# Graph-attention layer with residual layernorm: node block 1 taken whole up to eight late j tiles, and the row sums of ten loads taken off TensorE

## The diff under test

Block 1's tiles 0 to 23 are now loaded whole (loads 32 to 55); only tiles 24 to 31 come in two halves (loads 56 to 63 and 64 to 71, 0.5 MB each). The sums of the second half of the columns, gathered so far in the banks of the first, are copied out by ScalarE (`keep_early`) and added back by a product with the identity in the last stage. r of block 1 is spread through one bank and kept in SBUF (`r_late`), and moved to PSUM for loads 38 to 63. GpSimd's share of the weights is gone: VectorE makes all 2048 columns in one operation, and ScalarE masks all 2048. For ten loads of block 0 (5, 7, ... 23) TensorE leaves the row-sum product out; ScalarE makes a copy of probs scaled by the factor of j (`scale_probs`), GpSimd adds it up in `den_sum` in four pieces of 512, and one product with ones brings that into the bank. The prologue makes all of Wh's first half before load 0, has more idle products, and moves the load of the weights to another queue.

```diff
-WARM = (5, 2)
+WARM = (5, 3, 3, 4)
+LATE = 8
+B_FROM = 2 * 32 - LATE
+C_FROM = B_FROM + LATE
+TOTAL = C_FROM + LATE
-SUM_BANKS = ((3, 4, 5), (0, 1, 2), (5, 6, 7))
+SUM_BANKS = ((4, 5, 6), (0, 1, 2), (3, 4, 5))
-PARTS = ((0, 0, 8), (0, 8, 8), (1, 0, 8), (2, 0, 4), (2, 4, 4))
+PARTS = ((0, 0, 8), (0, 8, 8), (1, 0, 8), (1, 8, 4), (1, 12, 4))
-TURN_AT = (33, 35, 49)
+TURN_AT = (34, 35, C_FROM + 1)
...
+R_AT = (15, 18, 21, 24)
+R_MOVE_AT = 38
+EARLY_AT = C_FROM + 2
+SUMMED = (5, 7, 9, 11, 13, 15, 17, 19, 21, 23)
...
# gpsimd: cap, find_edges and own_weights are removed
+            def add_scaled(k):
+                pool.wait_ge(scaled_ready, k + 1)
+                for c in range(QUARTERS):
+                    cols = slice(c * BANK, (c + 1) * BANK)
+                    if k > 1:
+                        pool.wait_ge(den_added, QUARTERS * (k - 2) + c + 1)
+                    pool.tensor_tensor(den_sum[:, cols], den_sum[:, cols], scaled[:, k % 2, cols], ALU.add)\
+                        .then_inc(den_added, 1)
...
# scalar
-                act.activation(dve_cols(mask[:, n % MASKS, :], n), dve_cols(ring[:, n % RING, :], n), ACT.Relu)\
+                act.activation(held(mask[:, n % MASKS, :], n), held(ring[:, n % RING, :], n), ACT.Relu)\
                    .then_inc(mask_ready, 1)
+            def scale_probs(k):
+                n = SUMMED[k]
+                act.wait_ge(probs_ready, n + 1)
...
+                act.activation(scaled[:, k % 2, :] if k else den_sum[:, :], probs[:, n % PROBS, :], ACT.Copy,
+                               scale=v[:, n, D:D + 1]).then_inc(scaled_ready, 1)
...
+            for n in range(1, TOTAL):
                 make_mask(n)
+                if n - MASKS + 1 in SUMMED:
+                    scale_probs(SUMMED.index(n - MASKS + 1))
...
# vector
+                dve.scalar_tensor_tensor(out=held(probs[:, n % PROBS, :], n),
+                                         in0=r_now.rearrange("p (c n) -> p c n", c=QUARTERS)[:, :, cols_of(n)],
+                                         scalar=q[:, tile_of(n):tile_of(n) + 1], in1=held(mask[:, n % MASKS, :], n),
+                                         op0=ALU.max, op1=ALU.min).then_inc(probs_ready, 1)
...
# tensor
+                for part in (DEN, LOW, HIGH):
+                    if part == DEN and n in SUMMED:
+                        continue
...
+                if n == A_LOADS - 2:
+                    pe.wait_ge(den_added, QUARTERS * (len(SUMMED) - 1))
+                    for c in range(QUARTERS):
+                        pe.matmul(ps[quarter(c), SUM_BANKS[0][DEN], :], ones[:, 0:SQUARE],
+                                  den_sum[:, c * BANK:(c + 1) * BANK], start=False, stop=False)
+                if n == EARLY_AT:
+                    for k, part in enumerate((DEN, LOW, HIGH)):
+                        pe.wait_ge(early_kept, k + 1)
+                        pe.matmul(ps[:, SUM_BANKS[2][part], BANK // 2:BANK], ident[:, :], early[:, part, :],
+                                  start=False, stop=False)
```

More of the change, by code:

```diff
@@ L41 @@
 Z_BANKS = (6, 7)
-OWN_BANKS = (4, 5)
-SPARE = (6, 7)
-PARTS = ((0, 0, 8), (0, 8, 8), (1, 0, 8), (2, 0, 4), (2, 4, 4))
+WH_BANKS = (4, 5)
+SPARE = 7
+IDLE = 6
+PARTS = ((0, 0, 8), (0, 8, 8), (1, 0, 8), (1, 8, 4), (1, 12, 4))
 TAIL = (3, 4)
-TURN_AT = (33, 35, 49)
[L51 to L64, removed]
+TURN_AT = (34, 35, C_FROM + 1)
+DIVIDE_AT = (36, 37, C_FROM + 2)
+ADD_H_AT = (38, 40, C_FROM + 3)
+EXP_AT = (40, 41, C_FROM + 6)
+ADD_EXP_AT = (39, 41, C_FROM + 4)
+AVERAGE_AT = (41, 43, C_FROM + 5)
+SQUARE_AT = (46, 48, TOTAL - 1)
+SUM_SQ_AT = (45, 47, TOTAL - 1)
+WH_AT = (1, 4)
+TURN_WH_AT = (3, 6)
 SUM_X_AT = 8
@@ L78, in gat_layer @@
     HALF = BLOCK // 2
-    assert 2 * D == P and 2 * SQUARE == D and N == BLOCKS * BLOCK and JT == A_LOADS == 2 * HALF_LOADS
+    assert 2 * D == P and 2 * SQUARE == D and N == BLOCKS * BLOCK and JT == A_LOADS
     with ExitStack() as ctx:
@@ L107, in gat_layer @@
         e_rows = sb("e_rows", [P, 2, BANK])
-        r_own = sb("r_own", [P, BANK])
+        r_late = sb("r_late", [P, BLOCK])
         x_sum = sb("x_sum", [P, 1])
-        x_copy = sb("x_copy", [P, N // 2], BF16)
+        scaled = sb("scaled", [P, 2, BLOCK])
+        den_sum = sb("den_sum", [P, BLOCK])
         x_sums = sb("x_sums", [P, P])
@@ L124, in by_part @@
         def by_part(name, *cols):
-            return [sb(f"{name}{p}", [P, tiles, *cols]) for p, (_, _, tiles) in enumerate(PARTS)]
+            of = [sb(f"{name}{p}", [P, tiles, *cols]) for p, (_, _, tiles) in enumerate(PARTS[:TAIL[0]])]
+            return of + [of[0][:, 0:4], of[0][:, 4:8]]
         den_s = by_part("den_s", SQUARE)
@@ L211, in landed, with tile_of, node_block, sums_at @@
         def landed(n):
[L213 to L229, removed]
+            return 16 * (n // RING + 1)
+        def tile_of(n):
+            return n if n < A_LOADS else n - A_LOADS if n < C_FROM else n - A_LOADS - LATE
+        def node_block(n):
+            return 0 if n < A_LOADS else 1
+        def sums_at(n):
+            return 0 if n < A_LOADS else 1 if n < C_FROM else 2
+        def cols_of(n):
+            return slice(0, BANK) if n < B_FROM else slice(0, BANK // 2) if n < C_FROM else slice(BANK // 2, BANK)
+        def held(t, n):
+            wide = cols_of(n).stop - cols_of(n).start
+            return t[:, 0:QUARTERS * wide].rearrange("p (c n) -> p c n", c=QUARTERS)
+        early = e_rows[:, :, :].rearrange("p h n -> p (h n)")[:, 0:3 * BANK // 2].rearrange("p (k n) -> p k n", k=3)
         def flat(t):
@@ L237, in x_cols @@
         def x_cols(p):
-            at = (sum(tiles for _, _, tiles in PARTS[:p])) * D
+            at = (PARTS[p][0] * TILES + PARTS[p][1]) * D
             return slice(at, at + PARTS[p][2] * D)
@@ L255, in _ @@
                 sp.wait_ge(mask_ready, masked(n - RING))
-                if RING < n < RING + B_FROM:
-                    sp.wait_ge(edges_ready, n - RING)
+                rows = adj[node_block(n), tile_of(n)]
                 if n < B_FROM:
[L259 to L265, removed]
+                    sp.dma_start(ring[:, n % RING, :], rows).then_inc(adj_landed[n % RING], 16)
+                else:
+                    sp.dma_start(held(ring[:, n % RING, :], n),
+                                 rows.rearrange("p (c n) -> p c n", c=QUARTERS)[:, :, cols_of(n)])\
+                        .then_inc(adj_landed[n % RING], 16)
             for p in range(len(PARTS)):
@@ L334, in scale @@
                     .then_inc(y_ready[p], 1)
+            def add_scaled(k):
[6 more added lines that the diff above has]
+                        .then_inc(den_added, 1)
             pool.wait_ge(small_ready, 1)
             pool.wait_ge(w_ready, 1)
[L338 to L360, removed]
+            pool.wait_ge(first_turned, 2)
+            weigh(slice(OWN, JH))
+            pool.wait_ge(wh_turned, 2)
+            weigh(slice(JH, JT))
+            for k in range(1, len(SUMMED)):
+                add_scaled(k)
+            pool.wait_ge(edgeless_ready, 1)
+            pool.wait_ge(xn_landed, 16)
+            extend_x(0)
+            extend_x(1)
+            centre(0)
+            centre(1)
+            scale(0)
+            scale(1)
+            extend_x(2)
+            centre(2)
+            pool.wait_ge(y_stored[0], 16)
             for p in TAIL:
                 extend_x(p)
+            scale(2)
         @block.scalar
         def _(act):
-            act.dma_start(weights_s[:, :], weights_in).then_inc(w_landed, 16)
             def make_first_mask(rest):
@@ L402, in _ @@
                .then_inc(q_ready, 1)
+            exp_rows(1)
             act.activation(v[:, :, D], gt[:, :, SQUARE // 2], ACT.Exp, bias=bias_w[:, :], scale=SLOPE)\
                .then_inc(w_ready, 1)
-            exp_rows(1)
             make_first_mask(1)
-            keep_r()
-            make_mask(1)
-            for n in range(2, TOTAL):
+            for n in range(1, TOTAL):
                 make_mask(n)
+                if n - MASKS + 1 in SUMMED:
+                    scale_probs(SUMMED.index(n - MASKS + 1))
                 if n == SUM_X_AT:
@@ L413, in _ @@
                     act.wait_ge(xt_landed[1], 16)
-                    act.activation(x_copy[:, :], xt_s[:, :], ACT.Copy, accum_out=x_sum[:, :]).then_inc(x_sum_ready, 1)
+                    act.activation(scaled[:, 1, :], xt_s[:, :], ACT.Copy, accum_out=x_sum[:, :]).then_inc(x_sum_ready, 1)
+                if n == EARLY_AT + MASKS - 1:
+                    keep_early()
+                for c in range(QUARTERS):
+                    if n == R_AT[c] + 2:
+                        keep_r(c)
+                if n == R_MOVE_AT:
+                    move_r()
                 if n == MEAN_AT + MASKS:
@@ L440, in weights @@
             def weights(n):
-                blk = block_of(n)
                 dve.wait_ge(mask_ready, masked(n))
@@ L444, in weights @@
                     dve.wait_ge(probs_used, n - PROBS + 1)
```

(113 more changed lines are left out.)

146 lines of the change are left out of this document (58 added, 88 removed).

## The program it belongs to

```python
def reference(x, adj, L0_gnn_W, L0_gnn_a):     # x 4096x64 f32, adj 4096x4096 int32 (0 or 1)
    Wh = h @ W                                  # h = x
    e = (Wh @ a1)[:, None] + (Wh @ a2)[None, :]
    e = leaky_relu(e, negative_slope=0.2)
    scores = where(adj > 0, e, -9e15)
    attention = softmax(scores, axis=1)
    h_prime = attention @ Wh
    return layernorm(x + elu(h_prime), axis=-1) # eps 1e-5, no scale and shift
```

## Where the time went without the edit

| | before |
|---|---|
| time, median of 3 | 211.0 us |
| the profiled execution | 210.97 us, span 209.2 us |
| busy: TensorE / VectorE / ScalarE / GpSimd | 190.0 / 166.5 / 121.1 / 104.5 us |
| chain that ended last, by engine | PE 53%, DVE 28%, issue 10%, POOL 4% |
| DMA, in block 0's loads and in block 1's halves | 417 to 426 GB/s, and about 348 GB/s |

### One profiled run, no edit

The page is one execution under the profiler, slowest core; times in us unless marked ns, Lnnn a source line. Parts: engine busy times, 40 slices in busy tenths (PEclk is TensorE's granted clock), DMA queues, the critical chain, the costliest instruction groups (busy, mean ns, idle before and its releaser), DMA issues.

```text
span 209.2 us, 5717 instructions
## 1 busy us (share of the span) xinstructions
PE 190.0 (91%) x2414; PEld 84.6 (40%) x2414; DVE 166.5 (80%) x200; ACT 121.1 (58%) x88; POOL 104.5 (50%) x123
## 2 busy tenths in 40 slices
PE   4959999999999999999999999899999999999900
PEld 4423423233332333323235554454565545556500
DVE  2268574998079977755879999999999999999494
ACT  2246581977238765555663567675776756953042
POOL 3004999999999999999721401015414001050040
PEclk9995899999999999999999999999999999999995
DMA  5999999999999999999999999999999999980001
GB/s 182 396 426 423 418 423 423 418 417 420 418 420 421 418 421 415 416 347 350 349 349 348 349 349 348 347 348 348 349 348 349 347 347 350 346 302 29 3 0 50
DMA packets 39865, 70.75 MB, mean 338 GB/s; under 512 B 1696, under 2 KB 34848, under 8 KB 35744
## 3 DMA queue, kind: packets, MB, share of 16 engines
q1 hardware_dynamic: 39696, 70.26, 92.9%
q10 hardware_dynamic: 144, 0.13, 0.2%
HBM read 69.34 MB, written 1.05 MB: 337 GB/s over the span
## 4 chain that ended last, share of the span: by engine, by line
PE 53%; DVE 28%; issue 10%; POOL 4%; DMA 2%; ACT 1%; DVEq 0%; POOLq 0%; ACTq 0%
PE ps L680 47%; DVE probs L449 19%; DMA weights_s<-in_weights 2%; PE ps L664 2%; PE ps L649 2%; POOL probs L305 1%; DVE h_s L496 1%; DVE xe_s L508 1%; DVE row_sum L513 1%; POOL edges L297 1%; POOL capped L289 1%; DVE xe_s L502 1%; DVE sq_sum L524 1%; PE ps L657 1%; DVE den_s L477 1%
## 5 line engine op out<-in xcount | busy, mean ns | idle before, releaser
L680 PE MATMUL ps<-probs,v 128*32 128x256 f32 (+1 forms) x2304 | 172.2, 454 | 3.1 <-DVE probs L449 2.6
L449 DVE SCALAR_TENSOR_TENSOR probs<-ps,q,mask 128x1024 f32<-128x1024 f32 (+1 forms) x95 | 132.9, 1448 | 10.3 <-PE ps L680 10.2
L377 ACT ACTIVATE mask<-ring 128x2048 bf16<-128x2048 int32 (+1 forms) x63 | 106.8, 1700 | 56.6 <-DVE probs L449 52.4
L680 PEld LDWEIGHTS ps<-probs,v 128*32 128x32 f32 x2304 | 75.4, 110 | 97.2 <-issue 49.1
L305 POOL TENSOR_TENSOR probs<-capped,edges 128x512 f32<-128x512 f32 x31 | 39.8, 1285 | 0.0
L289 POOL TENSOR_SCALAR capped<-r_own,q 128x512 f32<-128x512 f32 x31 | 21.9, 707 | 19.0 <-ACT r_own L387 16.3
L325 POOL TENSOR_TENSOR h_s<-xe_s,mean 128x512 f32<-128x512 f32 x3 | 3.1, 1043 | 34.2 <-DVE mean L515 34.2
L297 POOL TENSOR_SCALAR edges<-ring 128x512 f32<-128x512 int32 x31 | 19.0, 613 | 0.0
L316 POOL TENSOR_TENSOR xe_s<-edgeless,iso 128x512 f32<-128x512 f32 (+1 forms) x5 | 4.4, 871 | 27.3 <-DVE den L480 27.3
L330 POOL TENSOR_TENSOR rstd<-var,minus_half 128x8 f32<-128x8 f32 x3 | 5.0, 1651 | 14.6 <-DVE var L528 14.6
L391 ACT ACTIVATE exp_s<-h_s 128x512 f32<-128x512 f32 (+1 forms) x5 | 2.7, 535 | 10.0 <-DVE h_s L496 10.0
(11 more groups left out here) (72 smaller groups left out, 63.4 us busy)
## 6 DMA issues: line engine op xcount, KB each, us to landing
ring<-in_adj SPq DMA_DIRECT2D x66, 512.0 KB, 8.7
ring<-in_adj SPq DMA_DIRECT2D x31, 1024.0 KB, 12.2
xt_s<-in_xt SPq DMA_DIRECT2D x2, 512.0 KB, 5.0
xn_s<-in_xn SPq DMA_DIRECT2D x1, 1024.0 KB, 24.0
out<-h_s SPq DMA_DIRECT2D x3, 256.0 KB, 8.4
out<-h_s SPq DMA_DIRECT2D x2, 128.0 KB, 1.9
weights_s<-in_weights ACTq DMA_DIRECT2D x1, 129.0 KB, 4.7
```

The costliest lines, as they stand in the source:

```text
L377: act.activation(dve_cols(mask[:, n % MASKS, :], n), dve_cols(ring[:, n % RING, :], n), ACT.Relu)\
L449: made = dve.scalar_tensor_tensor(out=probs[:, n % PROBS, at:at + wide], in0=banks[:, R_BANK[blk] * BANK:R_BANK[blk] * BANK + wide], scala ...
L680: mm = pe.matmul(ps[quarter(c), SUM_BANKS[blk][part], 0:wide], v[:, jt, part * SQUARE:(part + 1) * SQUARE], probs[:, n % PROBS, at + c * w ...
```

## Timing with the edit

The kernel now needs 1.3% more time.

The changed kernel takes 213.66 us (median of 4, 213.58 to 214.14) against 211.33 us before on the same chips: a ratio of 1.0127, 95% interval 1.0086 to 1.0167. It is slower by 1.3%. The profiled executions have spans of 211.9 and 209.2 us. In 8 of the 40 runs of the kernel before that were made beside the experiments it took about 209 us instead of 211, and these runs are in the ratios given there.

What follows compares the result with a forecast made beforehand. ScalarE was to pace loads 8 to 26 of block 0, and TensorE and VectorE to bound block 1. -3 us from the start, +5 from ScalarE and -2 from block 1 meant about no change: 210.5 us, range 204.0 to 215.0.

Steps and rivals of the forecast that it cites:

- an earlier start: Start of block 0: without GpSimd's three operations and Wh's products ahead, load 4 begins near 30 us, not 33.25; 3 us gained.
- the offload is worth nothing: Block 0: the gain from ten row sums, 8.6 us of TensorE products, is eaten by ScalarE's masks and scaled copies.
- GpSimd's additions: Block 0: GpSimd's four additions for a scaled copy, at 1286 ns each, just fit.
- the price of ScalarE: Block 0, loads 8 to 26: ScalarE sets the pace at 2.87 us a load, 60 us in all; +5 us.
- a gain of 2: Block 1: TensorE needs 84 us, VectorE 88, as before; 86 expected, so 2 us gained.
- the tail is unchanged: Behind the last product: the tail stays at 11.5 us.
- The strongest way to the other side: Whole kernel: ScalarE's work fits beside the loads, the products' saving survives, TensorE's sum gives 203 us; no separate chance given.

## Review

### Why the prediction was wrong

I forecast 210.5 us, about no change, with chances of 0.42 for faster and 0.35 for slower; 213.66 us lies in the range (204 to 215) and on the less likely side of the two. The sum was -3 us from an earlier start, +5 from ScalarE, -2 from block 1 and nothing from the tail. By the marks in the trace, start and ScalarE together came to +0.5 instead of +2, block 1 to +1.3 instead of -2, and the tail to +0.9 instead of 0.

**What was right: the offload is worth nothing.** The prediction said that the ten row sums, 8.6 us of TensorE, would be eaten by ScalarE, which needs 2.87 us a load for masks and scaled copies. It is the main reason why this change brings no gain. ScalarE was busy for all of the time from 36 to 91 us. With the ten products put back on TensorE, and no copies, block 0 took 90.4 us from its first product to its last, exactly as with the offload (213.04 us in all); with the products left out and nothing in their place 86.6 us (208.83 us); with ScalarE's copies added to that, and GpSimd's additions still absent, 90.5 us (213.71 us). GpSimd's additions were rightly said to fit. That TensorE with all its products needs the same 90.4 us as ScalarE with its copies is a coincidence of this kernel.

**What was too dark: the price of ScalarE.** I booked 5 us of loss against 3 us of gain from the start, so load 31 ending 2 us later than before. It ended 0.5 us later. A shorter start is there (load 5 begins at 34.2 us instead of 36.5), and the ScalarE stretch costs 2.8 us instead of 5. I had put ScalarE's work on loads 8 to 26 at 60 us by adding up the lengths of its instructions; it took 57.2, since neighbours overlap by 0.1 us.

**What failed: the step on block 1 and the tail, "a gain of 2" and "the tail is unchanged".** I summed VectorE's instructions at the lengths they had before, 87.4 us (written as 88; the 12 us in it for the elu and layernorm steps stood in no row), and took 86. The products behind block 0 took 90.8 us where they had taken 89.5, and the tail 11.6 instead of 10.7. Against the 86 us the error is 4.8 us; as a change it is 3.3, because I had set the kernel before at 88 us by a row that leaves out the last of its products (it ends at 197.7 us, the products at 198.5). The tail adds 0.9. The main cause of the slowdown is that VectorE and GpSimd hold each other up, a term that the forecast put at nothing. The change keeps r of block 1 in SBUF for loads 32 to 37 and 64 to 71, just where GpSimd makes its residual adds and its last centring step. VectorE instructions are drawn out there: iso (a comparison on 8 columns) from 0.17 to 0.78 us, two divides from 0.68 to 1.78, two weights from 2.48 to 3.27. These add up to 3.6 us. In the tail a mean goes from 0.17 to 0.94 beside a step of part 2 that the change had moved there. With GpSimd's steps cut from 512 to 4 elements a row and every VectorE instruction kept, the products took 87.0 us (3.8 less), the tail 10.7 (0.9 less), and the kernel 208.91 us: 1.1% faster than before instead of 1.3% slower. The start and block 0 were the same in both to 0.2 us. VectorE waits for only 2.3 us between 104.6 and 200 us and so sets the pace, and each lengthening arrives at the end: with GpSimd's steps cut the products of load 42 begin 1.9 us earlier (137.1 instead of 139.0), and the last stage gives another 1.9. The 87.0 us, 2.5 less than before, also suggest that "a gain of 2" was about the right size for the layout by itself; but that run has next to no GpSimd steps and is a bound.

The Trainium skill states this in "SBUF — State Buffer", section "SBUF: two separate sides": a VectorE and a GpSimd instruction exclude each other for their whole length if VectorE's has two SBUF inputs and GpSimd's reads SBUF, or if VectorE's is in a two-port mode. The trace agrees: GpSimd's residual add takes 1.28 us beside weights with r in PSUM and 3.21 us beside weights with r in SBUF, and it ends 1.2 us after they do. That r's place in SBUF is what sets the collision off ahead of the tail rests on this comparison and on the rule; no run moved r back to PSUM, and the change also moved some of these steps (the first divide from load 34 to 36).

**Not the cause.** The crowding of part 2's steps into the last eight half loads, my first reading of the trace after: with sixteen late tiles the kernel takes 213.68 us, the same. Leaving part 2's steps out altogether gave 210.15 us, but that removes the collisions in the last stage and the tail with them, and in its profile 1.2 us came from an earlier start.

**The strongest way to the other side that I named** was 203 us if ScalarE's work fitted. With that work left out the kernel took 208.8, and two things lie between. The collisions are still in that run; without them it would be at about 204 us, an estimate from 208.8 less the 4.8 of the cut steps, which no run shows. And in block 0 only 3.8 of the 8.6 us came back: masks waited for loads that land about 2.49 us apart and behind copies of r in ScalarE's queue. For slower I had named no way, and there the answer lay.

**Still open.** Not tried: a kernel with GpSimd's steps moved beside weights that read r from PSUM (loads 38 to 63), one with r in PSUM all along, and a smaller number of r copies in ScalarE's queue. Why the start of load 0 differs by up to 3.7 us between kernels with nearly the same prologue is open as well. The cut steps leave parts 0 to 2 without residual, so that run measures a bound and is no kernel.

### What to carry to other kernels

Before work is moved from the busiest engine, add up the engine that receives it, load by load, in the stretch where it lands: here ScalarE, with two masks and a copy every 5.5 us, took 2.75 us a load, and 3.0 with the copies of x and r, in place of TensorE's 2.58, and nothing came of 8.6 us. When an operand of VectorE moves from PSUM to SBUF, list what GpSimd does at that time; the instruction itself keeps its length or nearly so, and its neighbours grow by 0.6 to 1.1 us each. An average rate below the limit is not enough where the work comes in a lump after a late load: with five offloaded row sums, 2.4 us of ScalarE a load, load 31 ended 74.5 us behind the mask of load 8, the late one, with ten 75.3, and with the row sums left out 70.7. Compare such stretches from a mark behind which nothing else moves.

### What the runs showed of the hardware

- The length of VectorE's weights does not depend on where r lies: 2.34 us for 2048 columns from PSUM and, where GpSimd is idle, 2.34 from SBUF. What differs is what GpSimd can do beside them: its adds of 512 columns took 1286 ns beside weights from PSUM, 36 times, and the residual add 3.2 us beside weights from SBUF.
- Short VectorE steps pay most: beside GpSimd's additions a step of 64 columns with both inputs in SBUF took 1.24 us, and 0.23 without them.
- A ScalarE copy whose scale is a column in SBUF takes 1990 ns for 2048 columns, the mask of as many 1898 to 1911 ns. The Trainium skill, "ScalarE: Activation LUTs", section "What ACT_TABLE_LOAD costs", puts 93 ns on each such operand; the trace agrees, with 79 to 92 ns. In a row such instructions overlap by 0.1 us: 11 masks of 1.91 us took 19.90.
- Half loads, with rows of 1 KB, moved 348 GB/s in the kernel before, and whole ones 420 GB/s in both. The faster landing of block 1 was worth nothing here: with twice as many half loads the time stayed at 213.7 us, and in the changed kernel no mask waited for a load after 35 us.
- The first product of load 0 began between 16.1 and 19.8 us in the profiled executions of kernels with nearly the same prologue (19.07 in the changed kernel, 16.08 in the one without part 2's steps). The edits hardly touch what lies ahead of it. Where load 8 lands, 1.8 us of the difference is left (33.0 to 34.8 us), and a whole time can move by that. Spans between marks inside the run are the better measure: from the mask of load 8 to the end of load 31 it was 75.3 us in five of the kernels, whatever the start.
